# Transformer stage: turned keys copied by ScalarE, half the value buffer filled by GpSimd, tokens transposed without a copy

## What was changed

ScalarE no longer copies the tokens; TensorE transposes them straight from the token buffer, and waits itself for them. The two copies of `keys` out of PSUM move from VectorE to ScalarE, behind `h1` and ahead of `qz`. VectorE fills only the second plane of `v_tok`; GpSimd copies its upper 64 rows into the first plane, at the step `values`, ahead of its work for `Wo`.

```diff
-    ACT = "turn att project mapq A1 mapk h1 qz weights F1 A0".split()
+    ACT = "turn att project mapq A1 mapk h1 keys qz weights F1 A0".split()
...
@@ gpsimd
+                    if step == "values":
+                        pool.wait_ge(emptied["n1"], slot.fill("n1", "values") + 2)
+                        pool.nop(nofuse=True)
+                        nc.gpsimd.tensor_copy(v_tok[0:SPAN, :, 0, :, 0:D],
+                                              v_tok[0:SPAN, :, 1, :, 0:D]).then_inc(s["v_own"], 1)
                     if step == "Wo":
...
@@ tensor
-                        wait(pe, "o_now", slot, 1)
+                        if slot.of("in") < B:
+                            pe.wait_ge(normed, slot.of("in") + 1)
+                        else:
+                            pe.wait_ge(s["o_new"], slot.of("in") + 2)
                         free("w0")
+                        tokens = sequence_of(mem["o"], sequence["in"])
                         for c in range(TILES):
-                            t = nc.tensor.transpose(ps["w0"][:, chunk(c)], o_now[:, c, :], mem["ident"][:])
+                            t = nc.tensor.transpose(ps["w0"][:, chunk(c)], tokens[:, chunk(c)], mem["ident"][:])
...
                     elif step == "sums":
-                        wait(pe, "v_tok", slot, 1)
+                        ready("n1", "values")
+                        wait(pe, "v_own", slot, 1)
...
@@ scalar
-                        nc.scalar.copy(o_now[:].rearrange("p c d -> p (c d)"),
-                                       sequence_of(mem["o"], sequence["in"])).then_inc(s["o_now"], 1)
...
+                    elif step == "keys":
+                        for half, bank in enumerate(("w0", "w1")):
+                            full(bank)
+                            nc.scalar.copy(k_tok[:].rearrange("p t c (s n) -> p (t c) s n", s=2, n=SPAN)[:, :, half, :],
+                                           ps[bank][:].rearrange("p (c n) -> p c n", n=SPAN)
+                                           ).then_inc(emptied[bank], 1)
...
@@ vector
                     if step == "values":
                         wait(dve, "v_pad", slot, 0)
+                        wait(dve, "v_own", slot, 0)
                         full("n1")
-                        for span, size in ((1, P), (0, SPAN)):
-                            t = nc.vector.tensor_tensor(
-                                v_tok[0:size, :, span, :, 0:D],
...
-                    elif step == "keys":
-                        for half, bank in enumerate(("w0", "w1")):
-                            full(bank)
-                            nc.vector.tensor_copy(k_tok[:].rearrange("p t c (s n) -> p (t c) s n", s=2, n=SPAN)[:, :, half, :],
...
+                        nc.vector.tensor_tensor(
+                            v_tok[:, :, 1, :, 0:D], ps["n1"][:].rearrange("p (c h d) -> p c h d", c=TILES, h=H),
+                            bv[:].rearrange("p (h d) -> p h d", h=H).unsqueeze(1).broadcast_to([P, TILES, H, D]),
+                            ALU.add).then_inc(emptied["n1"], 1)
```

More of the change, by code:

```diff
@@ L846, in transformer_block @@
         next_cols, next_rows = sb("next_cols", [P, 4 + FT]), sb("next_rows", [P, 7 * P])
-        o_now = sb("o_now", [P, TILES, P])
         oT = sb("oT", [P, SEQ])
@@ L881, in transformer_block @@
         emptied = {k: sem("emptied_" + k) for k in plan.BANKS}
-        EVENTS = dict(o_now=1, o_bias=1, k_sums=3, kv=4, v_tok=1, v_pad=1, den=2, inv=2,
+        EVENTS = dict(o_bias=1, k_sums=3, kv=4, v_own=1, v_pad=1, den=2, inv=2,
                       stats=8, mv=8, eps=2, rstd=2, xn=8, scaled=2, h1b=1, o_new=1)
-        PHASE = {n: "in" if n in ("o_now", "k_sums", "kv", "v_tok", "v_pad") else "mix" if n in ("den", "inv") else "out"
+        PHASE = {n: "in" if n in ("k_sums", "kv", "v_own", "v_pad") else "mix" if n in ("den", "inv") else "out"
                  for n in EVENTS}
@@ L989, in body @@
                         nc.gpsimd.tensor_tensor(out, scaled[:], b, ALU.add).then_inc(s[name], 1)
-                begin(pool, "o_bias rstd scaled h1b o_new")
+                begin(pool, "o_bias rstd scaled h1b o_new v_own")
                 flat = v_tok[:].rearrange("p c s h d -> p c s (h d)")
@@ L1291, in _ @@
                 act.sem_inc(made_out["act"], 1)
-                begin(act, "o_now")
                 pipeline(act, plan, weights_in, weights_out, body, plan.ACT)
@@ L1372, in body @@
                         wait(dve, "v_pad", slot, 0)
+                        wait(dve, "v_own", slot, 0)
                         full("n1")
-                        for span, size in ((1, P), (0, SPAN)):
-                            t = nc.vector.tensor_tensor(
-                                v_tok[0:size, :, span, :, 0:D],
[L1377 to L1380, removed]
-                    elif step == "keys":
-                        for half, bank in enumerate(("w0", "w1")):
-                            full(bank)
-                            nc.vector.tensor_copy(k_tok[:].rearrange("p t c (s n) -> p (t c) s n", s=2, n=SPAN)[:, :, half, :],
-                                                  ps[bank][:].rearrange("p (c n) -> p c n", n=SPAN)
-                                                  ).then_inc(emptied[bank], 1)
+                        nc.vector.tensor_tensor(
+                            v_tok[:, :, 1, :, 0:D], ps["n1"][:].rearrange("p (c h d) -> p c h d", c=TILES, h=H),
+                            bv[:].rearrange("p (h d) -> p h d", h=H).unsqueeze(1).broadcast_to([P, TILES, H, D]),
+                            ALU.add).then_inc(emptied["n1"], 1)
                     elif step == "sums":
@@ L1412, in body @@
                             dve.nop(nofuse=True)
-                        wait(dve, "v_tok", slot, 1)
+                        wait_emptied(dve, "n1", slot, "values")
                         for g in range(2):
@@ L1477, in body @@
                         statistics(slot, 1)
-                begin(dve, "k_sums kv stats mv eps xn den inv v_tok v_pad")
+                begin(dve, "k_sums kv stats mv eps xn den inv v_pad")
                 pipeline(dve, plan, weights_in, weights_out, body, plan.DVE)
```

## The program it belongs to

```python
for l in range(N_LAYER):                      # 6 layers, 16 heads of 8
    q, k, v = proj(Wq[l], bq[l]), proj(Wk[l], bk[l]), proj(Wv[l], bv[l])
    Qp = _favor_phi(q, omega[l])              # exp(+-u - norm): 16 features a head
    Kp = _favor_phi(k, omega[l])
    a = _causal_linear_attention(Qp, Kp, v)   # causal sums of Kp^T v, normalised
    a = a @ Wo[l] + bo[l]
    h1 = _layer_norm(out + a, g1[l], be1[l])
    y = relu(h1 @ W1[l] + bf1[l]) @ W2[l] + bf2[l]
    out = _layer_norm(h1 + y, g2[l], be2[l])
```

## Where the time went without the edit

| | |
|---|---|
| time, median of 3 runs | 3484.2 us (3482.96 to 3488.33) |
| profiled execution | 3485.95 us, span 3484.2 us |
| TensorE busy, whole span | 3127.2 us, 90% |
| VectorE, ScalarE, GpSimd busy | 71%, 56%, 36% |
| stretch 2500 to 2600 us (transformer): TensorE, VectorE, ScalarE, GpSimd | 92.23, 76.63, 55.83, 32.42 us of 100 |
| granted clock of that stretch | 1.00 |

### Profiler output for the unedited kernel

How to read it: one execution, slowest core, us unless ns; L and a number is a source line. 1 busy time by engine, 2 the same in 40 slices (tenths; PEclk the granted TensorE clock), 3 DMA queues, 4 the chain that set the end, 5 groups by cost and what they waited for, 6 DMA issues and landing times. The chain is left out here.

```text
span 3484.2 us, 125333 instructions
## 1 busy us (share of the span) xinstructions
PE 3127.2 (90%) x53104; PEld 2329.9 (67%) x53104; DVE 2488.2 (71%) x6333; ACT 1943.7 (56%) x4014; POOL 1248.7 (36%) x980
## 2 busy tenths in 40 slices
PE   3999999999999999799968989999999999967998
PEld 2777777777777776577746666666666666645776
DVE  3776677767676666677657877778777777757775
ACT  1666666666666666566544555555555554525664
POOL 3333333333333333355513233332333323334554
PEclk9999999999999999899989999999999999988999
DMA  2100001000000000233300000000000000002333
GB/s 93 34 28 31 31 30 34 27 31 30 31 30 31 27 27 27 80 110 112 96 27 3 3 18 3 18 3 3 18 3 14 7 3 3 3 1 86 111 113 107
DMA packets 75861, 129.36 MB, mean 37 GB/s; under 512 B 11312, under 2 KB 21040, under 8 KB 74928
## 3 DMA queue, kind: packets, MB, share of 16 engines
q1 hardware_dynamic: 75312, 121.36, 10.9%
HBM read 85.15 MB, written 2.62 MB: 25 GB/s over the span
## 5 line engine op out<-in xcount | busy, mean ns | idle before, releaser
L673 ACT ACTIVATE a_prob<-a_s,a_shift,a_scale 128x128 f32<-128x128 f32 (+3 forms) x512 | 311.7, 613 | 238.0 <-DVE a_shift L759 226.6
L1789 POOL TENSOR_TENSOR ffn_weighed<-ffn_silu,ffn_shares 128x512 f32<-128x512 f32 x256 | 332.9, 1303 | 265.7 <-ACT ffn_silu L1753 244.7
L756 DVE TENSOR_REDUCE a_neg_max<-a_s 128x2 f32<-128x256 f32 (+3 forms) x256 | 209.2, 817 | 301.2 <-PE a_s L575 301.1
L401 POOL TENSOR_TENSOR a_k_sin<-a_k_swap,sin_swap 128x512 f32<-128x512 f32 x64 | 82.4, 1288 | 777.8 <-DMA a_k_swap<-a_k_own 777.8
L978 POOL TENSOR_TENSOR t_rstd<-t_var_eps,minus_half 128x4 f32<-128x4 f32 x96 | 97.7, 1017 | 729.9 <-DVE t_var_eps L1356 729.9
L1276 ACT COPY t_num<-t_n 128x512 f32<-128x512 f32 x96 | 56.2, 585 | 453.5 <-PE t_n L1061 453.0
L1905 DVE TENSOR_TENSOR ffn_ps_u<-ffn_weighed,ffn_ps_u 128x512 f32<-128x512 f32 x256 | 177.5, 694 | 154.1 <-POOL ffn_weighed L1789 152.9
L1426 DVE TENSOR_TENSOR t_mixed<-t_s,upto 128x512 f32<-128x512 f32 x384 | 238.3, 683 | 10.6 <-PE t_s L1037 9.0
L1753 ACT ACTIVATE ffn_silu<-ffn_ps_g 128x512 f32<-128x512 f32 x272 | 163.2, 600 | 129.1 <-PE ffn_ps_g L1643 112.9
L661 ACT COPY a_probT<-a_t 128x128 f32<-128x128 f32 (+3 forms) x512 | 193.9, 433 | 66.1 <-PE a_t L590 62.8
L1738 ACT CAST ffn_h_hi<-ffn_ps_u 128x512 fp32r<-128x512 f32 x272 | 159.3, 586 | 122.6 <-DVE ffn_ps_u L1905 117.7
(11 more groups left out here) (230 smaller groups left out, 8901.2 us busy)
## 6 DMA issues: line engine op xcount, KB each, us to landing
ffn_shares<-ffn_spread SPq DMA_DIRECT2D x256, 256.0 KB, 3.2
a_k_swap<-a_k_own SPq DMA_DIRECT2D x128, 128.0 KB, 2.1
a_y_swap<-a_y_own SPq DMA_DIRECT2D x128, 128.0 KB, 2.0
a_staged<-in_pairs SPq DMA_DIRECT2D x8, 384.0 KB, 3.0
t_next<-in_t_w SPq DMA_DIRECT2D x12, 256.0 KB, 3.1
t_next_rows<-in_t_rows SPq DMA_DIRECT2D x6, 448.0 KB, 4.2
x<-in_x SPq DMA_DIRECT2D x8, 256.0 KB, 5.1
out<-x SPq DMA_DIRECT2D x1, 2048.0 KB, 8.7
```

The source lines that it names most:

```text
L673: nc.scalar.activation(prob[c % 2][h][:, 0:(c + 1) * P], ps[f"s{h}"][:, 0:(c + 1) * P], ACT.Exp, bias=shift[:, k:k + 1], scale=scale[slot. ...
L756: nc.vector.tensor_reduce(neg_max[:, two], ps_s[:, :, 0:(c + 1) * P], AX.X, ALU.max, negate=True).then_inc(s["negs"], 1)
L1789: nc.gpsimd.tensor_tensor(weighed[n % 2][:], silu[n % 2][:], shares[k % RING][:], ALU.mult).then_inc(weighed_done, 1)
```

## A guess before measuring

TensorE, busy about 92% of the transformer stage, was taken as the bound, so changes count only where it waits. About +39 us for the late layer norm and -9 us for the transposes gave +30 us: 3514 us, range 3488 to 3535.

## Timing with the edit

The kernel needs nearly the same time, 0.5% more.

The kernel after took 3500.86 us (median of 5, 3496.14 to 3506.08) against 3484.2 us: ratio 1.005 (95% interval 1.0034 to 1.0066), slower by 12 to 23 us.

A forecast was written before the change was run, and what follows sets the result against it.

The forecast's parts named there:

- taking the key copies and half of the value work from VectorE: VectorE's relief: counted as nothing, since 0.97 us of waiting for F1's last product and 0.33 us for o_bias stood behind.
- `o_bias` 1.2 us later at VectorE: On GpSimd the copy, estimated at 0.61 us, waits for the value add; VectorE gets o_bias near 2204.2, 1.2 us later.
- TensorE's turning of the normalised tokens: On TensorE, behind the layer norm: would begin near 2208.75 instead of 2207.93; 0.8 to 0.9 us in 46 slots.
- F1 and the rest of the slot follow by the full delay: The feed-forward part's first product and what follows come 0.8 to 0.9 us later in 46 slots, about +39 us.
- The gain of the direct transposes: TensorE's waits ahead of the transposes of the tokens, 10.2 us in 40 slots, mostly go: about -9 us.
- The cost of the late layer norm: The layer norm behind o_bias moves as a whole, delaying TensorE 0.8 to 0.9 us in 46 slots: about +39 us.
- Contention: Rival from the experiments: GpSimd's copying disturbs VectorE wherever it stands; about 3500 us with the copy behind o_bias; no chance given.
- ScalarE had room for the keys: On ScalarE: it could take the key copies moved from VectorE; no cost in us was given.

## Review

### Why the prediction was right in its course and too large in its sum

The main cause: GpSimd's copy of half the values stands ahead of the sum of residual and bias (`o_bias`) in GpSimd's order, and has to wait for VectorE's value add first. With this copy alone in the old kernel the time rose by 0.85% (interval 0.58 to 1.13%, 20 to 39 us of 3484.2). With the whole change kept and the copy only moved behind the sum, the kernel took 3474.45 us, 0.38% faster than before (interval 0.27 to 0.50%), where the change as made was 0.50% slower. So where the copy stands decides the sign. The copying as such costs nothing that could be measured: with the copy behind the sum a pass of the stage's software pipeline (a slot) took 26.27 us, and with the values wholly on VectorE, the rest of the change kept, 26.28 us (3473.23 us in all).

- The forecast said that taking the key copies and half of the value work from VectorE would give nothing, because idle time stood behind both. That held. In the slot shown VectorE's wait for `o_bias` grew from 0.33 to 2.05 us. Where it had waited 1.75 us for the keys, copied them for 1.29 us and waited 0.18 us for F1 (the first product of the feed-forward part), it now waited 2.74 us for F1. The next wait, for F1's last product, was 0.97 us in both. The keys on ScalarE, with the values left on VectorE and the direct transposes, gave a ratio of 0.9964 to before; the direct transposes without the keys gave 0.9956. The two intervals overlap widely, and the slot that comes back is 26.28 us in both, so moving the keys has no effect that could be measured. No run moved the keys alone.
- The forecast put `o_bias` 1.2 us later at VectorE, by the rest of the value add, an estimated 0.61 us of copying and two hand-offs. Measured from the value add it came 1.13 us later; the copy took 0.60 us.
- The forecast put TensorE's turning of the normalised tokens 0.8 to 0.9 us later in a slot. Measured from the value add, it came 0.78 us later in a slot of the changed kernel (6.55 us before, 2201.38 to 2207.93; 7.33 after, 2208.21 to 2215.54), of which 0.64 us show as idle time of TensorE.
- The step that was mis-sized is the next one: that F1 and the rest of the slot follow by the full delay, +39 us. About 0.13 us a slot came back right behind. Before, ScalarE, which takes the turned tokens to SBUF for F1, was still at its last exponential until 2208.73 when they lay ready at 2208.53, so F1 started 1.65 us after the turning began (2207.93 to 2209.58). In the changed kernel ScalarE was idle when they came, and it was 1.52 us (2215.54 to 2217.06). With the copy alone in the old kernel the slot that comes back went from 26.38 us to 27.08 us; 0.7 us in 46 slots are 32 us, and that run measured 30 (20 to 39), where 39 was forecast.
- The gain of the direct transposes came out larger than forecast, but its size is less sure. The forecast took 9 us, from a row that covered 40 of the stage's 48 slots. In that stretch the idle time of TensorE ahead of the transposes fell from 10.2 to 2.0 us with the direct transposes alone, near to the forecast; over the whole stage it fell from 23.0 to 11.2 us, 11.8 us less. In time that run was faster by 0.44% (interval 0.28 to 0.59%, 10 to 21 us).
- Together: +30 and -15 are +15, and the change measured +17 (12 to 23), against +30 forecast. The direction and the cause were right. The cost of the late layer norm was set about 9 us too high and the gain about 6 us too low, and both errors push the sum the same way.
- Contention was a rival with a plausible ground. The Trainium skill, page "SBUF — State Buffer", section "Who interferes with whom", says that VectorE and GpSimd share a pair of ports, but that a VectorE instruction with at most one input in SBUF, outside its two-port modes, does not contend with GpSimd. The trace agrees: with the copy behind the sum it runs beside VectorE's add of `o_bias`, which reads PSUM and one SBUF buffer; in the changed kernel VectorE idled while the copy ran. The copy took 605 ns in the median in both places, the add 692 ns in the mean in both.
- The forecast said that ScalarE had room for the keys. The room was real but not empty: ScalarE's last step for the hidden layer, which had waited 0.62 us for TensorE, followed the step before it at once in the changed kernel, and TensorE did not wait for it in the slot shown.

### What to carry to other kernels

Moving work to an engine that is 36% busy is not safe by that share alone. What matters is where the work stands in that engine's order: ask what comes right behind it there, and who waits for that. Here 0.60 us of copying, with its wait, ahead of a result that VectorE already waited for cost about 30 us, and behind that result it cost nothing that could be measured. A change of several parts is worth taking apart: one part here gained 10 to 21 us, one had no measurable effect, and the third outweighed both.

### What was not expected of the hardware

The same 128x512 copy of the keys out of PSUM took ScalarE 587 ns and VectorE 686 ns, in the mean of 80 each; here the difference bought nothing, since TensorE's product of keys and values idled 0.0 us ahead of itself with either.
